# Moving the first norm of a pair, and its transposes, in a fused transformer layer

### What does this kernel compute?

```python
x = x + attention(layernorm(x))     # qkv, rotation by head index, causal softmax, projection
x = x + experts(layernorm(x))       # gate: top 2 of 6, softmax of the two; gelu(x W1 + b1) W2 + b2
# layernorm(x) = (x - mean) / sqrt(var + 1e-5), over the 128 channels
```

### What does the change do?

VectorE makes the statistics of pair p+2 in front of first_sums(p, 1), behind the second expert, and the norm of pair p+2 in front of the third expert, both in step p. GpSimd's inverse root for them moves in front of the second sequence's key sums. TensorE's transposes of xn and ScalarE's copy to xnT, for pair p+1, become the first work of step p. The first norm of pair 1 moves into the start-up.

```diff
 # GpSimd, step
                 add_keys(p, 0, 4, NKS)
-                if more:
-                    add_keys(p, 1, 0, NKS)
                 if loads:
                     front_root(p + 2)
+                if more:
+                    add_keys(p, 1, 0, NKS)
 # ScalarE, step
+                if more:
+                    front_x(p + 1)
                 if prev:
                     gate_rows(f)
                 exp(p, 4)
                 if prev:
                     gate_exp(f)
-                if more:
-                    front_x(p + 1)
                 exp(p, 5)
 # VectorE, step
                 maxima(p, 1, 0, 1)
-                if more:
-                    front_norm(p + 1)
                 first_sums(p, 0)
...
                 if prev:
                     weigh(f, 1)
+                if loads:
+                    front_stats(p + 2)
                 first_sums(p, 1)
                 outputs(p, 0)
                 if more:
                     maxima(p + 1, 0, 0, 1)
+                if loads:
+                    front_norm(p + 2)
                 if prev:
                     weigh(f, 2)
-                if loads:
-                    front_stats(p + 2)
 # VectorE, start-up
             front_stats(1)
+            front_norm(1)
             step(0, True, True, prev=False)
 # TensorE, step
+                if more:
+                    front_x(p + 1)
                 if prev:
                     gate_rows(f)
                 value(p, buf, 0)
...
                 value(p, buf, 1)
-                if more:
-                    front_x(p + 1)
                 score(p, buf, 5)
```

More of the change, by code:

```diff
@@ L477, in step @@
                 add_keys(p, 0, 4, NKS)
+                if loads:
+                    front_root(p + 2)
                 if more:
                     add_keys(p, 1, 0, NKS)
-                if loads:
-                    front_root(p + 2)
                 inverse_root(moments2[:, :, 1], x2_moments, var_eps2[:, :], x2_var, rstd2[:, :], x2_rstd, p)
```

### Where does the old version spend its time?

How to read it: one execution, slowest core, us unless ns; L and a number is a source line. 1 busy time by engine, 2 the same in 40 slices (tenths; PEclk the granted TensorE clock), 3 DMA queues, 4 the chain that set the end, 5 groups by cost and what they waited for, 6 DMA issues and landing times.

```text
span 570.7 us, 17830 instructions
## 1 busy us (share of the span) xinstructions
PE 439.2 (77%) x7391; PEld 304.9 (53%) x7391; DVE 345.4 (61%) x895; ACT 248.4 (44%) x385; POOL 198.3 (35%) x205
## 2 busy tenths in 40 slices
PE   2224748598689879887988978886988798799887
PEld 1112424246466556645664746654664566476676
DVE  6335615575368826894589637882689457836633
ACT  1202212235535546443645644553645373447261
POOL 4602416243063325352263307332535244320000
PEclk9755755559789989999899979997999998879989
DMA  6650370006300460027101640047002800000000
GB/s 188 159 72 3 102 132 2 4 24 163 50 3 21 121 115 3 7 72 163 17 4 47 154 53 3 22 123 111 2 13 77 147 6 4 20 5 2 20 1 19
DMA packets 44879, 32.20 MB, mean 56 GB/s; under 512 B 20085, under 2 KB 43144, under 8 KB 43272
## 3 DMA queue, kind: packets, MB, share of 16 engines
q1 hardware_dynamic: 44808, 31.14, 24.9%
HBM read 19.20 MB, written 11.53 MB: 54 GB/s over the span
## 4 chain that ended last, share of the span: by engine, by line
PE 31%; issue 20%; DVE 18%; POOL 13%; SPq 6%; DMA 6%; ACT 5%; DVEq 0%; POOLq 0%; ACTq 0%
POOL p_sum L471 11%; PE down L1105 10%; PE up L1093 6%; DVE neg_max L713 4%; DVE xn L678 3%; SPq L365 3%; SPq L366 3%; DMA q_stack<-maxT 2%; PE att L1044 2%; DMA k_scratch<-k_parts 2%; ACT probs L551 2%; DVE acc L824 2%; PE max L975 1%; PE score L1009 1%; PE att L1027 1%
## 5 line engine op out<-in xcount | busy, mean ns | idle before, releaser
L471 POOL TENSOR_TENSOR p_sum<-p_sum,probs 128x256 f32<-128x256 f32 (+2 forms) x120 | 107.9, 900 | 106.3 <-ACT probs L551 95.5
L713 DVE TENSOR_REDUCE neg_max<-max 128x4 f32<-128x1024 f32 (+2 forms) x96 | 100.1, 1043 | 65.4 <-PE max L975 65.4
L551 ACT ACTIVATE probs<-score 128x512 f32<-128x512 f32 (+1 forms) x160 | 83.1, 550 | 114.8 <-PE score L1009 110.9
L1105 PE MATMUL down<-w_sb,hidden 128*128 128x128 f32 x720 | 95.6, 288 | 3.0 <-ACT hidden L557 3.0
L1105 PEld LDWEIGHTS down<-w_sb,hidden 128*128 128x128 f32 x720 | 87.8, 199 | 12.8 <-ACT hidden L557 7.9
L824 DVE SCALAR_TENSOR_TENSOR acc<-down,combine,acc 128x128 f32<-128x128 f32 x180 | 50.6, 343 | 50.8 <-PE down L1105 50.7
L557 ACT ACTIVATE hidden<-up,b_col 128x512 f32<-128x512 f32 x87 | 57.6, 687 | 49.9 <-PE up L1093 49.6
L471 POOL TENSOR_TENSOR p_sum<-probs 128x896 f32<-128x896 f32 x15 | 31.4, 2097 | 125.6 <-ACT probs L551 125.6
L1027 PE MATMUL att<-probs,v_diag 128*32 128x256 f32 (+7 forms) x1024 | 60.7, 326 | 3.6 <-ACT probs L551 2.1
L1003 PE MATMUL score<-mask_k,ident_b 64*32 64x64 bf16 (+1 forms) x1280 | 32.5, 196 | 37.7 <-DMA q_stack<-maxT 36.9
L1009 PE MATMUL score<-q_stack,k_stack 51*32 51x160 bf16 (+7 forms) x2048 | 54.6, 243 | 0.3 <-issue 0.3
(11 more groups left out here) (135 smaller groups left out, 641.8 us busy)
## 6 DMA issues: line engine op xcount, KB each, us to landing
q_stack<-q_scratch SPq DMA_DIRECT2D x48, 128.0 KB
k_stack<-k_scratch SPq DMA_DIRECT2D x48, 128.0 KB
k_scratch<-k_parts SPq DMA_DIRECT2D x32, 128.0 KB, 1.8
q_scratch<-q_parts SPq DMA_DIRECT2D x24, 128.0 KB, 1.8
xs<-L_attn_x SPq DMA_DIRECT2D x8, 256.0 KB, 4.8
v_scratch<-v_tok SPq DMA_DIRECT2D x8, 256.0 KB, 2.4
v_diag<-v_scratch SPq DMA_DIRECT2D x32, 64.0 KB, 2.9
layer_out<-acc SPq DMA_DIRECT2D x8, 256.0 KB, 2.3
```

The source lines that it names most:

```text
L471: pool.tensor_tensor(total, sofar, new, ALU.add).then_inc(key_sums, 1)
L551: nc.scalar.activation(probs_of(u, 1)[:, 0, :], score_ps[n % 2][:, 0:UNIT_COLS[u]], ACT.Exp, scale=SCALE).then_inc(exps, 1)
L713: nc.vector.tensor_reduce(neg_max[:, b * NQ + qt, :].rearrange("p (f m) -> p f m", f=2)[:, :, hp:hp + n], max_ps[:, :, 0:n * keys].rearran ...
L1105: last = mm(banks[e % len(banks)][:, t * C:t * C + C], hidden[:, (e * CH + c) % HIDS, t * P:t * P + P], w2_sb[:, e * CH + c, :], start=(c ...
```

### How fast was the old version?

| quantity | value |
|---|---|
| time, median of 3 runs | 566.68 us (565.97 to 574.75) |
| profiled execution: its own time, its span | 572.51 us, 570.7 us |
| TensorE busy | 439.2 us, 77% of the span |
| VectorE busy | 345.4 us, 61% |
| ScalarE busy | 248.4 us, 44% |
| GpSimd busy | 198.3 us, 35% |
| mean granted TensorE clock | 0.865 of full speed |
| chain that ended last | TensorE 31%, issue 20%, VectorE 18%, GpSimd 13% |

### What was predicted before the run?

Bound taken: VectorE's chain at the head of each step, then SyncE's queue with the shift last, on which TensorE waits 3.71 us. Seven steps of 0.9 us give 6.3 us, 566.7 to about 560.5; predicted 561 us, range 556 to 566.5.

### Faster or slower?

The edit saved 0.71% of the run time.

| quantity | before | after |
|---|---|---|
| time, median of 20 runs | 571.50 us | 565.69 us |
| ratio of after to before, with 95% interval | | 0.9929 (0.9904 to 0.9954) |
| profiled execution: its own time, its span | 572.51, 570.7 us | 563.92, 562.1 us |
| TensorE busy, mean granted clock | 439.2 us, 0.865 | 443.7 us, 0.857 |
| VectorE busy | 345.4 us | 347.4 us |

The change makes the kernel faster by 0.71% (0.46 to 0.96%), 4.0 us. The ratio leaves out the executions that were over 1.5% slower than the fastest of their kernel, which is why it is nearer to 1 than the quotient of the two medians.

A forecast was written before the change was run, and what follows sets the result against it.

The forecast's parts named there:

- The head gains 0.55 to 1.2 us, 0.9 in the middle: VectorE's chain opening each step: four norm instructions (2.45 us) leave, but TensorE's logits limit the gain to 0.55 to 1.2 us.
- What is saved at the head moves the shift, and with it the rest of the step: SyncE issues the maxima's shift last, behind work queued on VectorE; VectorE's 0.9 us saving reaches the shift and the step's end.
- The second half of the step, whose maxima run 1 us earlier, was counted with nothing: Second half: maxima about 1 us earlier, but row sums wait for GpSimd, busy 7.75 us without a gap; counted as nothing.
- The norm fits in its gap: VectorE before the third expert: the norm lands in 1.34 us of idle time, about what its four instructions take when not held up.
- The sum, seven steps of 0.9 us, 6.3 us: Seven steps carry a next pair; each gains 0.9 us, 6.3 us in all, from 566.7 to about 560.5 us.
- The transposes moved ahead: TensorE, start of step: transposes of xn ahead of the gate's take up to 0.66 us of the 1.2 us waiting time.
- The other side: Strongest slower case: logits 0.66 us later, GpSimd's sums hold VectorE, statistics wait for x; 0.5 us lost a step, 570 us.

### Why was the prediction right in its direction and too large in its size?

The main cause of the outcome: the change takes 1 us a step out of the head, VectorE's chain ahead of the stores of q, k and v, and SyncE issues the shift of the second sequence's maxima last behind those stores and 12 loads, so the second half of the step waits for it. That this link carries the time is shown by the kernel before with only that issue moved 2.5 us forward: each step took 5.3 us less, 535.5 us against 569.8. The change shortens the same path, but of its 1 us only 0.2 us arrives at the shift in the mean of ten profiled steps and 0.55 us at the end of the step, and it gains 0.71% in all. A low spell of TensorE's clock (a stretch at 1.2 GHz and not 2.4), which moves from behind the shift into the head in half of these steps, explains most of what is missing at the shift; what is missing at the end of the step stays open.

Point by point:

- **The head gains 0.55 to 1.2 us, 0.9 in the middle.** Right in size: v_tok starts 13.12 us into the step and not 14.08. Wrong in its reason. It was said that TensorE's logits, with the transposes now ahead of them, set the new start. They were ready before VectorE came to them. What sets it is GpSimd: its sum holds up whichever VectorE instruction of that kind comes next, before the first of the four norm instructions (1.68 us, where the others took 0.33), after it the copy to p_sum (1.68 us, where it took 0.21), both until 3.42 us into the step. The gain is the other three norm instructions. With the transposes alone put back, VectorE's copy of the logits started at the same 3.34 us. The Trainium skill, "Advanced Engine Details and Errata", section "VectorE Performance Modes", says that VectorE's second SBUF port is shared with GpSimd, and that GpSimd's instructions and VectorE's two-port ones block each other. The trace agrees in that the copy and the norm's tensor_scalar, each 1.68 us long, end within 0.1 us of GpSimd's sum.
- **What is saved at the head moves the shift, and with it the rest of the step.** This is the step that failed: the sum hands the whole gain of the head on to the end of the step, and the runs showed 1 us at the head become 0.2 us at the shift and 0.55 us at the end. Where SyncE's queue set the shift, with as many slow issues in it (1.2 us or more, where 0.6 is usual) as in the same step before, it came 0.65 to 1.2 us earlier, as forecast (steps of the changed kernel and of a variant with more work on TensorE in the head). In 5 of the 10 profiled steps of pairs 2 to 6 the shift waited for the copy of the maxima instead, issued 25.7 to 25.8 us into the step, where the kernel before had a mean of 25.3. There TensorE's granted clock was 0.68 in the stretch 8 to 24 us, and the copy started at 25.1 us and not 22.3. Ahead of the fall TensorE had waited 1.64 us for the gate's weights, a wait that was 1.05 us before, since the transposes no longer stood in that stretch. With the wait filled with matmuls the clock stayed at 1.00 in the head in all five steps, and with the transposes put back (wait 0.26 us or none) in all five too. The Trainium skill, "TensorE: Matmul & The Clock Gate", section "What's actually happening", has the array's clock set by how busy it was of late; these runs agree, as the fall in the head came behind the longest wait only.
- **What the spell in the head costs by the end of the step.** Less than it looks: the five steps that had it took 61.10 us in the mean and the five without it 61.00, since the rest of the step, at full clock behind the shift, took 35.35 us and not 36.40. And the changed kernel with the gate's wait filled, its head free of the spell in all five steps, took 570.9 us, no less than the changed kernel's 566.9. So the spell isn't shown to be what keeps the gain small, nor is it ruled out: the five steps with it had one slow issue of SyncE, those without it seven, and the matmuls that filled the wait were longer than the wait.
- **The second half of the step, whose maxima run 1 us earlier, was counted with nothing.** Right: with the statistics alone moved the kernel took 571.6 us against 570.5, ratio 1.0018 (0.9987 to 1.0050). The norm fits in its gap, 1.11 us where 1.34 was free.
- **The sum, seven steps of 0.9 us, 6.3 us.** Mis-sized: the ratio gives 4.0 us of 566.7, and 0.4% when repeated. Five middle steps gave 0.55 us each in two profiles of the changed kernel against the one of before. The transposes moved ahead, for which the forecast took up to 0.66 us out of the head, did cost nearly as much as the change brings, but by another road: with them put back the time was 563.6 us, against 566.9 for the whole change beside it. There the head was another 0.43 us shorter, because GpSimd's second run of sums started 6.4 us into the step and not 5.8, behind more of the gate's small operations. The forecast had no term for TensorE's clock at all, though four of the five middle steps before show 0.70 to 0.73 behind the wait for the shift. In the timed executions the changed kernel's mean granted clock was lower (medians 0.864 in a set of twelve and 0.866 in one of twenty; 0.873 for the kernel before beside the twelve); among the twelve the slower executions were mostly those at the lower clock, among the twenty they were not.
- **The predicted time, 561 us from a base of 566.7.** The base was the median of three runs; over 20 runs the kernel before took 571.5 us. The measured 565.7 us lies inside the stated range, but it is a gain of only 1 us from the base used there, and the comparison that counts is the ratio.
- **The other side** was to be logits a full 0.66 us late and statistics waiting for the load of x. The logits were ready 3.14 us into the step, only 0.10 us later than before, and in time for VectorE. The wait for x did come, 2.7 to 3.7 us in 3 of the ten profiled steps, but behind it VectorE waited for the probabilities and the row sums all the same, and with the statistics alone moved the time didn't change (ratio 1.0018). GpSimd's sums did hold VectorE to the old time once, at 3.42 us; its second run of sums started 5.8 us into the step and not 7.0.

What stays open: in the step of pair 1 the kernel before took 66.51 us and the changed one 61.31 and 62.45, with TensorE at 0.50 of its clock in the first 8 us of it before and at 0.75 and 0.68 after. Of three variants with the old head, the one with the statistics alone moved took 66.3 us there at 0.50, those with the shift issued earlier and with the wait for it filled 57.5 and 61.7 us at 0.68 and 0.74, so that start varies by itself, and how much of the timed 4.0 us comes from it can't be told from so few profiles. Open too is why the steps with the full clock in the head gained 0.6 us and not 1.0; SyncE's slow issues lasted 7.4 us longer than usual ones in these five steps together, 4.4 us in the five before, which would be 0.6 us a step (an estimate). Nor was the length of the head's wait told apart from the work missing around it as what brings the fall.

### What carries over to other kernels?

When several engines' work joins in one queue of DMA issues, look at what stands last in that queue: here one small copy behind 12 loads held a whole half step, and moving the issue gained eight times what shortening the work ahead of it did. Work taken from a stretch in which TensorE waits for another engine makes that wait longer, and the clock can fall behind it, so TensorE work that can be done in that stretch is best left there: with the transposes put back there the kernel took 3.4 us less. Check a forecast against the granted clock of each stretch, before and after, and follow a gain to the end of the step: here a low spell that left one wait came back at the next, and one that came early spared the stretch behind it.

### What did the runs show of the hardware?

- A TensorE wait of 1.64 us in the head of a step was followed by a fall from 2.4 to 1.2 GHz in 5 of 8 steps; a wait of 1.25 us at the same place in none of 2, 0.9 to 1.05 us in none of 20, 0.26 us or less in none of 5.
- SyncE needs 0.63 us from one of these loads to the next (start to start), 12 of them 7.6 us at least; in most steps one or two issues took 1.2 to 2.0 us, in varying places, which moves the shift by a microsecond from step to step.
- A 128x4 operation of VectorE that takes 0.16 us by itself took 1.65 us behind a sum of GpSimd, and a 128x128 copy of 0.21 us took 1.68 us: here the length of the hold didn't go by the size of what is held, and when the first in line was moved away the next one was held until the same moment.
